# Head maximum kept in PSUM, some residuals and statistics moved to ScalarE, and row factors sent in one transfer

## The diff under test

The maximum of the head rows is written into PSUM (`top_ps`) in place of SBUF. For samples 5, 6 and 7 the residual no longer comes from a matmul: ScalarE writes scale times x plus bias into the bank (`res`), and `proj` adds onto it. The statistics of samples 4 and 6 are two ScalarE passes over x with an accumulated output (`statsum`, `statsq`) and four small GpSimd operations (`statfin`) in place of four `bn_stats` and a `bn_aggr` on VectorE. The three parts of a row factor go out in one transfer once the last part is there, and the DRAM layout changes with it. The step lists of all five engines are new.

```diff
-RES_ON_PE = [0, 1, 2, 3, 4, 5, 6, 7]
+RES_ON_PE = [0, 1, 2, 3, 4]
+STATS_ON_ACT = [4, 6]
...
-ROW_AT, START_AT, CHAN_AT = 104, 241, 242
+ROW_AT, START_AT, CHAN_AT, TOP_AT = 104, 241, 242, 245
...
 ORDER = {
     "PE": """
...
-        erow.7.3 urow.7.1 resp.7.0 urow.7.2 proj.7.0 resp.7.1 proj.7.1 urow.7.3 resp.7.2 resp.7.3 proj.7.2
-        proj.7.3
+        erow.6.0 heads.7 proj.5.0 proj.5.1 rowmax.7 erow.6.1 urow.6.0 sums.7 proj.5.2 urow.6.1 erow.7.0
+        erow.7.1 proj.5.3 proj.6.0 erow.7.2 erow.7.3 proj.6.1 urow.7.0 urow.7.1 proj.6.2 proj.6.3 urow.7.2
+        proj.7.0 proj.7.1 urow.7.3 proj.7.2 proj.7.3
     """,
     "ACT": """
...
+        expc.0.0 lnc.0.1 biasw.1 expc.0.1 sq.1.0 cw.1.0 devsq.2 statsum.4 rstd.2 sq.1.1 cw.1.1 biasw.2
+        statsq.4 sq.2.0 cw.2.0 lnc.1 exph.0 expc.1 chs.0 cw.2.1 sq.2.1 statsum.6 lnd.0 devsq.3 statsq.6
...
+        chs.6 lng.5.0 relu.4.0 relu.4.1 lnd.6 expg.5.0 lng.5.1 relu.4.2 relu.4.3 res.5.0 expg.5.1 res.5.1
+        relu.5.0 relu.5.1 lng.6.0 res.5.2 exph.7 expg.6.0 chs.7 lng.6.1 res.5.3 lnd.7 relu.5.2 res.6.0
+        expg.6.1 relu.5.3 res.6.1 lng.7.0 lng.7.1 res.6.2 res.6.3 expg.7.0 expg.7.1 lng.7.2 res.7.0 res.7.1
+        lng.7.3 expg.7.2 res.7.2 expg.7.3 res.7.3
     """,
     "DVE": """
-        stats.0 stats.1 mr.0 stats.2 cum.0.0 mr.1 stats.3 cum.0.1 stats.4 ratio.0.0 cum.1.0 mr.2 ratio.0.1
-        stats.5 max.0 cum.1.1 maxh.0 cum.2.0 ebias.0 stats.6 d.0 mr.3 cum.2.1 lnu.0 ratio.1 a.0.0 stats.7
+        stats.0 mr.0 stats.1 stats.2 cum.0.0 mr.1 cum.0.1 stats.3 ratio.0.0 ratio.0.1 stats.5 mr.2 cum.1.0
+        max.0 cum.1.1 maxh.0 ebias.0 stats.7 cum.2.0 ratio.1 a.0.0 d.0 lnu.0 cum.2.1 max.1 scan.0.0 maxh.1
...
     "SP": """
...
-        outu.6.0 stacku.5 outu.6.1 outu.6.2 stacku.6 store.1 store.2 store.3 store.4 store.5 store.6
+        oute.1 stacke.1 outu.1 stacku.1 oute.2 outu.2 stacke.2 stacku.2 oute.3 stacke.3 outu.3 store.0
+        oute.4 stacku.3 stacke.4 store.1 outu.4 stacku.4 oute.5 stacke.5 outu.5 store.2 stacku.5 oute.6
+        stacke.6 outu.6 stacku.6 store.3 store.4 store.5 store.6 storeh.7.0 storeh.7.1 storeh.7.2 storeh.7.3
...
-        top = sb("top", [C, N])
+        top_ps = head_ps[:, TOP_AT:TOP_AT + 1]
...
-            def e_part_out(n, p):
...
-                sp.dma_start(bounce[0, n % 2, p].rearrange("r j c -> j r c"), parts_e[n % 2][:, p, :]).then_inc(e_out[n], 16)
+            def e_parts_out(n):
+
+                sp.wait_ge(e_lo_done, n + 1)
+                for i in [i for i in DMA_SAMPLES if i < n and i % 2 == n % 2][-1:]:
+                    sp.wait_ge(e_stacked[i], 16)
+                sp.dma_start(bounce[0, n % 2], parts_e[n % 2][:, :, :]).then_inc(e_out[n], 16)
...
-                sp.dma_start(stack_e[n % 2][:, :, :], bounce[0, n % 2].rearrange("p r j c -> (p r) j c")).then_inc(e_stacked[n], 16)
+                sp.dma_start(stack_e[n % 2][:, :, :], bounce[0, n % 2].rearrange("(j r) p c -> (r p) j c", j=4)).then_inc(e_stacked[n], 16)
...
-                pe.wait_ge(mv_done, hi)
+                pe.wait_ge(mv_done, sum(i < hi for i in STATS_ON_DVE))
+                if any(i < hi for i in STATS_ON_ACT):
+                    pe.wait_ge(shift_done, 4 * sum(i < hi for i in STATS_ON_ACT))
...
+            def sum_of_x(n):
+
+                act.wait_ge(x_loaded[n], 16)
+                act.activation(wt[n][:, :], xt[n][:, :], ACT.Identity, bias=xt[n][:, 0:1], scale=-1.0,
+                               accum_out=shift_sum[:, n:n + 1]).then_inc(sum_done, 1)
+
+            def sum_of_squares(n):
+                act.wait_ge(sum_done, STATS_ON_ACT.index(n) + 1)
+                act.activation(wt[n][:, :], xt[n][:, :], ACT.Square, bias=xt[n][:, 0:1], scale=-1.0,
+                               accum_out=shift_sq[:, n:n + 1]).then_inc(sq_sum_done, 1)
...
+            def shifted_stats(n):
+
+                i = STATS_ON_ACT.index(n)
+                pool.wait_ge(sum_done, i + 1)
+                pool.tensor_scalar(shift_mean[:, n:n + 1], shift_sum[:, n:n + 1], 1.0 / TV, 1.0, ALU.mult,
+                                   ALU.mult).then_inc(shift_done, 1)
...
             def max_of_head(n):
                 dve.wait_ge(row_done, n + 1)
-                dve.reduce_max(top[:, n:n + 1], row_ps, axis=AX.X).then_inc(top_done, 1)
+                dve.reduce_max(top_ps, row_ps, axis=AX.X).then_inc(top_done, 1)
...
-                dve.scalar_tensor_tensor(out=ebias[:, n:n + 1], in0=top[:, n:n + 1], scalar=c_row[:, :],
+                dve.scalar_tensor_tensor(out=ebias[:, n:n + 1], in0=top_ps, scalar=c_row[:, :],
```

More of the change, by code:

```diff
@@ new lines @@
+        fill.2.1 fill.2 fill.2 fill.2.1 mean.0 fill.2.1 var.0 fill.2.1 bias.0 wide.0.0 mean.1 fillh.0.2
+        var.1 wide.0.1 fill.2.1 bias.1 wide.1.0 fillh.0.2 mean.2 var.2 wide.1.1 heads.0 bias.2 wide.2.0
+        rowmax.0 mean.3 wide.2.1 sums.0 erow.0.0 wide.3.0 heads.1 var.3 erow.0.1 rowmax.1 wide.3.1 bias.3
+        sums.1 mean.4 urow.0.0 var.4 wide.4.0 heads.2 urow.0.1 rowmax.2 bias.4 wide.4.1 erow.1.0 sums.2
+        resp.0.0 proj.0.0 erow.1.1 resp.0.1 wide.5.0 proj.0.1 resp.0.2 proj.0.2 urow.1.0 heads.3 wide.5.1
@@ new lines @@
+        rowmax.3 urow.1.1 resp.0.3 resp.1.0 erow.2.0 proj.0.3 proj.1.0 sums.3 erow.2.1 resp.1.1 proj.1.1
+        wide.6.0 resp.1.2 urow.2.0 proj.1.2 resp.1.3 heads.4 proj.1.3 urow.2.1 rowmax.4 resp.2.0 wide.6.1
+        erow.3.0 sums.4 proj.2.0 erow.3.1 resp.2.1 proj.2.1 wide.7.0 heads.5 resp.2.2 urow.3.0 rowmax.5
+        proj.2.2 resp.2.3 proj.2.3 urow.3.1 sums.5 resp.3.0 erow.4.0 proj.3.0 resp.3.1 erow.4.1 wide.7.1
+        proj.3.1 resp.3.2 proj.3.2 urow.4.0 heads.6 rowmax.6 resp.3.3 urow.4.1 proj.3.3 erow.5.0 resp.4.0
@@ L70 @@
[L70 to L79, removed]
@@ L80 @@
-        lng.6.1 relu.5.3 lnd.7 expg.6.1 lng.7.0 expg.7.0 lng.7.1 lng.7.2 expg.7.1 lng.7.3 expg.7.2 expg.7.3
+        devsq.0 rstd.0 scalewa.0 biasw.0 cw.0.0 devsq.1 sq.0.0 rstd.1 scalewa.1 sq.0.1 lnc.0.0 cw.0.1
+        expc.0.0 lnc.0.1 biasw.1 expc.0.1 sq.1.0 cw.1.0 devsq.2 statsum.4 rstd.2 sq.1.1 cw.1.1 biasw.2
+        statsq.4 sq.2.0 cw.2.0 lnc.1 exph.0 expc.1 chs.0 cw.2.1 sq.2.1 statsum.6 lnd.0 devsq.3 statsq.6
+        cw.3.0 sq.3.0 rstd.3 lnc.2 exph.1 cw.3.1 biasw.3 lng.0.0 chs.1 expc.2 devsq.4 sq.3.1 lnd.1 expg.0.0
@@ new lines @@
+        rstd.4 lng.0.1 sq.4.0 cw.4.0 expg.0.1 biasw.4 exph.2 lnc.3 chs.2 cw.4.1 sq.4.1 expc.3 relu.0.0 lnd.2
+        lng.1.0 cw.5.0 sq.5.0 expg.1.0 relu.0.1 lng.1.1 relu.0.2 cw.5.1 expg.1.1 lnc.4 exph.3 relu.0.3
+        relu.1.0 sq.5.1 chs.3 expc.4 lnd.3 relu.1.1 lng.2.0 sq.6.0 cw.6.0 expg.2.0 relu.1.2 lng.2.1 lnc.5
+        expg.2.1 exph.4 expc.5 chs.4 relu.1.3 sq.6.1 lnd.4 cw.6.1 relu.2.0 relu.2.1 sq.7.0 lng.3.0 cw.7.0
+        expg.3.0 lng.3.1 exph.5 relu.2.2 expg.3.1 chs.5 relu.2.3 lnc.6 relu.3.0 expc.6 lnc.7.0 lnd.5 lng.4.0
@@ L81 @@
+        relu.3.1 expc.7.0 expg.4.0 sq.7.1 lng.4.1 cw.7.1 relu.3.2 expg.4.1 exph.6 relu.3.3 lnc.7.1 expc.7.1
+        chs.6 lng.5.0 relu.4.0 relu.4.1 lnd.6 expg.5.0 lng.5.1 relu.4.2 relu.4.3 res.5.0 expg.5.1 res.5.1
+        relu.5.0 relu.5.1 lng.6.0 res.5.2 exph.7 expg.6.0 chs.7 lng.6.1 res.5.3 lnd.7 relu.5.2 res.6.0
+        expg.6.1 relu.5.3 res.6.1 lng.7.0 lng.7.1 res.6.2 res.6.3 expg.7.0 expg.7.1 lng.7.2 res.7.0 res.7.1
+        lng.7.3 expg.7.2 res.7.2 expg.7.3 res.7.3
     """,
     "DVE": """
-        stats.0 stats.1 mr.0 stats.2 cum.0.0 mr.1 stats.3 cum.0.1 stats.4 ratio.0.0 cum.1.0 mr.2 ratio.0.1
@@ new lines @@
+        mr.3 ebias.1 a.0.1 cum.3.0 scan.0.1 d.1 ratio.2 lnu.1 cum.3.1 mr.4 max.2 maxh.2 ebias.2 cum.4.0
+        a.1.0 d.2 scan.1.0 a.1.1 ratio.3 lnu.2 scan.1.1 max.3 cum.4.1 maxh.3 cum.5.0 ebias.3 a.2.0 scan.2.0
+        a.2.1 d.3 scan.2.1 ratio.4 lnu.3 cum.5.1 max.4 maxh.4 ebias.4 cum.6.0 a.3.0 d.4 ratio.5 lnu.4
+        scan.3.0 a.3.1 max.5 scan.3.1 maxh.5 ebias.5 cum.6.1 cum.7.0 d.5 a.4.0 scan.4.0 a.4.1 ratio.6 lnu.5
+        scan.4.1 max.6 ratio.7.0 maxh.6 cum.7.1 ebias.6 a.5.0 scan.5.0 a.5.1 d.6 scan.5.1 lnu.6 ratio.7.1
@@ L93 @@
+        a.6.0 max.7 scan.6.0 maxh.7 a.6.1 ebias.7 scan.6.1 d.7 lnu.7 a.7.0 a.7.1 scan.7.0 scan.7.1 final.6.0
+        a.7.2 final.6.1 scan.7.2 a.7.3 final.6.2 final.6.3 scan.7.3 final.7.0 final.7.1 y.7.3 final.7.2
+        final.7.3
     """,
     "POOL": """
-        biaso.0 sel.0 resid.0 rstd1.0 sel.1 sel.2 biaso.1 const.0 sel.3 resid.1 scalewa.2 rstd1.1 biaso.2
-        minus.0 scalewa.3 erest.0 scalewa.4 resid.2 resid.3 scalewa.5 rstd1.2 elo.0 urest.0 ulo.0 erest.1
-        elo.1 rstd1.3 biaso.3 rstd1.4 resid.4 minus.1 urest.1 resid.5 y.0.0 y.0.1 ulo.1 scalewa.6 biaso.4
@@ L98 @@
[L98 to L102, removed]
+        const.0 rstd1.0 sel.0 sel.1 scalewa.2 statfin.4 biaso.0 sel.2 resid.0 minus.0 scalewa.3 resid.1
@@ new lines @@
+        biaso.1 sel.3 biaso.2 erest.0 rstd1.1 elo.0 rstd1.2 scalewa.4 rstd1.3 urest.0 biaso.3 ulo.0
+        scalewa.5 minus.1 statfin.6 erest.1 elo.1 rstd1.4 urest.1 y.0.0 scalewa.6 biaso.4 resid.2 ulo.1
```

(55 more changed lines are left out.)

40 lines of the change are left out of this document (11 added, 29 removed).

## The computation

```python
def _gn(v, G=32, eps=1e-5):                      # group norm, no affine part
    ...
w = einsum('nctv,oc->notv', _gn(x), Wa) + ba     # 128 -> 128 channels, T*V = 1600 positions
w_sq = w * w                                     # 8 heads of 16 channels
denom = maximum(cumsum(w_sq, positions), 1e-12)
tmp = sum(w_sq / denom + denom_bias, channels of the head) * temp
Pi = softmax(tmp, positions)
dots = cumsum(w_sq * Pi) / (cumsum(Pi) + 1e-8)
y = -(w * Pi) * (1 / (1 + dots))
y = einsum('nctv,oc->notv', y, Wp) + bp + _gn(x)
out = x + relu(y)
```

## The kernel as it stood

| what | value |
|---|---|
| time, median of 3 runs (lowest, highest) | 152.41 us (151.38, 153.03) |
| profiled execution: time, span of its slowest core | 152.34 us, 150.8 us |
| spans of the 8 cores | 147.6 to 150.8 us |
| busy: PE, VectorE (DVE), ScalarE (ACT), GpSimd (POOL) | 126.7, 121.3, 102.7, 82.2 us |
| chain that ended last, by engine | PE 52%, DVE 16%, issue 14%, ACT 9%, DMA 4% |

### One profiled run, no edit

One profiled execution on the slowest core, in us unless ns is written; L12 is line 12 of the kernel. 1 busy time (PEld: TensorE's weight loads), 2 busy tenths in 40 slices (PEclk: granted clock), 3 DMA queues, 4 the chain that ended last, 5 costly groups with the idle time before them and its releaser, 6 DMA issues.

```text
span 150.8 us, 3441 instructions; the slowest of 8 cores (147.6 to 150.8 us)
## 1 busy us (share of the span) xinstructions
PE 126.7 (84%) x973; PEld 82.8 (55%) x973; DVE 121.3 (80%) x157; ACT 102.7 (68%) x167; POOL 82.2 (54%) x106
## 2 busy tenths in 40 slices
PE   5158786986699799976998999998999999999950
PEld 2043643654577596743765647646656665667620
DVE  0337878899969998979999999999978879499540
ACT  3002539858969757999989999999875786715400
POOL 0000392120750135631699699679979699995900
PEclk9999999999959857999999999999999999999999
DMA  3999999100000012003211421431443259150096
GB/s 84 235 311 290 327 357 324 58 7 0 2 0 4 0 41 58 15 17 78 59 29 29 98 53 43 98 74 47 183 128 69 65 208 421 68 215 7 20 406 228
DMA packets 9826, 17.94 MB, mean 119 GB/s; under 512 B 5488, under 2 KB 7536, under 8 KB 9808
## 3 DMA queue, kind: packets, MB, share of 16 engines
q1 hardware_dynamic: 9808, 17.72, 36.8%
HBM read 9.33 MB, written 8.40 MB: 118 GB/s over the span
## 4 chain that ended last, share of the span: by engine, by line
PE 52%; DVE 16%; issue 14%; ACT 9%; DMA 4%; DVEq 1%; ACTq 0%; SPq 0%
PE w_unit L502 13%; PE out_unit L609 10%; PE out_unit L618 10%; DVE g L927 5%; PE scan_unit L553 5%; DMA x<-in_x 4%; PE scan_unit L542 3%; DVE cum L866 3%; PE out_unit L442 2%; PE head_ps L519 2%; DVE bn L847 2%; ACT g L667 2%; DVE cum L874 2%; ACT cum L682 2%; PE head_ps L442 1%
## 5 line engine op out<-in xcount | busy, mean ns | idle before, releaser
L502 PE MATMUL w_unit<-x,wa_scaled 128*128 128x512 f32 (+1 forms) x64 | 31.9, 631 | 5.3 <-ACT w L673 3.7
L825 POOL TENSOR_TENSOR w<-w,r 128x800 f32<-128x800 f32 (+1 forms) x17 | 31.7, 1867 | 6.7 <-ACT r L722 6.7
L609 PE MATMUL out_unit<-x,residual 128*128 128x400 f32 x64 | 27.4, 514 | 0.0
L618 PE MATMUL out_unit<-w,wp_neg 128*128 128x400 f32 x64 | 26.7, 511 | 0.2 <-POOL w L825 0.2
L502 PEld LDWEIGHTS w_unit<-x,wa_scaled 128*128 128x128 f32 x64 | 13.4, 230 | 17.6 <-issue 17.2
L847 DVE BATCH_NORM_STATS2 bn<-x 128x6 f32<-128x400 f32 x32 | 16.1, 563 | 8.4 <-DMA x<-in_x 8.3
L830 POOL TENSOR_TENSOR w<-w,x 128x800 f32<-128x800 f32 x12 | 22.6, 1884 | 0.1
L714 ACT ACTIVATE scan_unit<-g,s_chan 128x800 f32<-128x800 f32 (+1 forms) x18 | 15.5, 860 | 5.8 <-DVE g L927 5.0
L667 ACT ACTIVATE g<-w_unit,bias_w 128x800 f32<-128x800 f32 x16 | 14.8, 925 | 6.2 <-PE w_unit L502 6.0
L722 ACT ACTIVATE r<-scan_unit 128x800 f32<-128x800 f32 (+1 forms) x18 | 13.8, 766 | 7.5 <-PE scan_unit L553 5.4
L927 DVE TENSOR_TENSOR_SCAN g<-g,spare_ps 128x800 f32<-128x800 f32 (+1 forms) x10 | 16.2, 1623 | 1.0 <-DVE g L917 0.9
(11 more groups left out here) (72 smaller groups left out, 185.0 us busy)
## 6 DMA issues: line engine op xcount, KB each, us to landing
x<-in_x SPq DMA_DIRECT2D x7, 800.0 KB, 14.1
out<-w SPq DMA_DIRECT2D x7, 800.0 KB, 5.2
bounce<-parts_e SPq DMA_DIRECT2D x18, 50.0 KB
stack_e<-bounce SPq DMA_DIRECT2D x6, 150.0 KB, 2.3
bounce<-parts_u SPq DMA_DIRECT2D x18, 50.0 KB
stack_u<-bounce SPq DMA_DIRECT2D x6, 150.0 KB, 2.4
x<-in_x SPq DMA_DIRECT2D x2, 400.0 KB, 4.8
out<-w SPq DMA_DIRECT2D x4, 200.0 KB, 4.5
```

Source lines behind the costliest of these rows:

```text
L502: mm = nc.tensor.matmul(w_unit[:, lo:hi], wa_scaled[n][:, :], xt[n][:, h * HALF + lo:h * HALF + hi], start=True, stop=True)
L609: nc.tensor.matmul(z_at(n, c)[:, lo:hi], residual[n][:, :], xt[n][:, at + lo:at + hi], start=True, stop=False, skip_group_check=True)
L618: mm = nc.tensor.matmul(z_at(n, c)[:, lo:hi], wp_neg[:, :], wt[n][:, at + lo:at + hi], start=False, stop=True, skip_group_check=True)
L825: pool.tensor_tensor(chunk(wt[n], n, c), chunk(wt[n], n, c), chunk(rt[n], n, c), ALU.mult).then_inc(y_pool, 1)
```

## Timing with the edit

Change in run time: -1.4%.

| | before | after |
|---|---|---|
| time, median | 152.16 us | 149.73 us |
| ratio to before (95% interval) | | 0.986 (0.982 to 0.990) |
| slowest core's span in the profiled execution | 150.8 us | 147.7 us |
| VectorE's last step ends, median of the 8 cores | 143.8 us | 143.8 us |
| from there to the end of the span, median of the 8 cores | 4.9 us | 2.3 us |

The kernel is 2.4 us faster. Executions in which the cores of one die ran at a lower granted clock and took some per cent longer are left out of every time and ratio here. The last two rows come from the traces of all eight cores, and they are the result in small: on the median core the computation ends at the same time as before, and all of the gain lies behind it, where only the last stores are under way.

What follows compares the result with a forecast made beforehand. The prediction took TensorE as the limit in the last third and VectorE ahead of it. 2 to 3 us from TensorE and 1 to 2 from VectorE, 3 to 5 us off 152.4, gave 148.7 us, range 145.5 to 153.0.

Steps and rivals of the forecast that it cites:

- TensorE's matmuls are worth 2 to 3 us at the end: In the last third, twelve residual chunks leave TensorE, at most 9.4 us, of which only 2 to 3 us were counted.
- VectorE's 4.5 us leave 1 to 2 us: Before 50 us, eight bn_stats leave VectorE, 4.5 us, of which 1 to 2 us were counted as kept.
- ScalarE's passes overrun by 4 us and the time is 154.5 us: Before 40 us, passes overrun ScalarE's idle time by about 4 us; end returns only 2 us; slower by over 1%: 0.18.
- sample 7's own chain: At the end, spreading, scan, ln, exp, product and projection of sample 7 set the time, so TensorE's gain is only 2 to 3 us.
- the single transfer: Sending the row factors at once costs or gives little, since the gather always waited for the last part.
- the one slow exponent bias: On the way of sample 7, the maximum in PSUM may spare this 1.36 us step, so at most that.

## Looking back

### Why the time was predicted and the reason was not

**The main cause.** The measured gain of 2.4 us is the place of one step in GpSimd's list. The addition of x to the second half of sample 5 used to stand behind two products of sample 7, and the stores of samples 5, 6 and 7 wait for it in order on SyncE. With it ahead of them, the time from VectorE's last step to the end of the span fell from 4.9 to 2.3 us on the median core, while the last step itself stayed at 143.8 us. With that one step put back in the changed kernel it took 152.71 us, 0.3% over the kernel before; with that one step moved in the kernel before, and nothing else, it took 149.84 us. Both directions are shown.

**The prediction's time.** It said 148.7 us with a range of 145.5 to 153.0 us, and faster as the likeliest; 149.73 us was measured. Its sum, 3 to 5 us, was made of 2 to 3 us from TensorE and 1 to 2 us from VectorE, both as an earlier end of the computation. That end did not move: the two terms, with the new lists around them, brought 0 on the median core. The gain came from something that the prediction did not name, when the last stores may start, so that the time came out near is luck. The diff of GpSimd's list and the DMA line of the page before (two slices idle, then full to the end) were there to read.

**Why the end did not move.** On the median core sample 7's exponent bias (the step ahead of its exponential) ended at 119.6 us before and at 124.3 us after, 4.7 us later; the stretch from it to VectorE's last step fell from 24.2 to 19.6 us, 4.6 us shorter. So the end of the kernel did get shorter, as the prediction had it, and by more, but it began as much later. Part of this is only order: in TensorE's old list the head sums of sample 7 stand ahead of all of sample 4's output chunks, in the new one behind them, so work that used to lie behind the exponent bias now lies ahead of it. How much of the 4.7 us that is, was not measured.

**"TensorE's matmuls are worth 2 to 3 us at the end."** The work did go: 24 fewer of these matmuls, 10.4 us of busy time by the page (27.4 to 17.0 us), where the prediction had 9.4 us at most. With the twelve residual chunks back on TensorE in the changed kernel it took 153.24 us, 3.5 us more, so inside the new lists the term was if anything too small. But it is worth that only there. In the lists of before, with the early addition already there, the same move raised the ratio from 0.984 to 1.005. A price read off a full engine held in one arrangement of the lists and had the wrong sign in the other. The twelve passes that ScalarE took over cost 682 ns each and not 591, 8.2 us in place of 7.1.

**"VectorE's 4.5 us leave 1 to 2 us."** With the statistics of samples 4 and 6 back on VectorE in the changed kernel it took 156.21 us, 6.5 us more. Yet against the kernel before nothing was kept: on core 1 VectorE was busy 109.5 us in the first 130 us before and 104.7 after (its stretches summed), so 4.8 us less work became 4.8 us more waiting. More than half of it, 2.5 us, is in 50 to 60 us. The trace shows a small candidate there: the second ScalarE pass for sample 6 ends before 45 us, but the last of the small GpSimd operations that finish these statistics starts at 49.9 us. GpSimd had stood idle for 5.48 us, until 47.1 us, for ScalarE's scale of samples 4 and 5, and then had other steps of its list ahead of these. TensorE waited 0.61 us for the result. VectorE's own waits are longer, 2.01 and 1.55 us for TensorE's head sums of sample 2, which stand behind a projection in TensorE's list. Two of the rows (the first with shortest, median, longest ns, first and last start):

```profile
L812 POOL TENSOR_SCALAR mean_var<-shift_sq,shift_mean x2: 293/294/294, 35.0 to 49.9; 128x1 f32<-128x1 f32 x2
...
47.09 0.38 POOL L824 TENSOR_SCALAR wa_scaled<-early,rstd 128x128 f32<-128x128 f32 x1 [5.48 <-ACT rstd L652]
```

This was read and not tested.

**"ScalarE's passes overrun by 4 us and the time is 154.5 us" (the other side).** ScalarE rose from 7.63 to 8.89 us busy in 30 to 40 us and reached 9.91 in 40 to 50 us, and sample 7's exponent bias did come 4.7 us later, near the 4 us that this side had. But with the passes taken out again and their work on VectorE it came a further 6.5 us later, at 130.8 us, and the kernel was slower: the passes cost less than they spare. And behind the exponent bias 4.6 us came back, not 2.

**What the freed TensorE did.** The prediction said that the end would hang on sample 7's own chain; it missed that this chain gets slower when TensorE waits. In 120 to 130 us TensorE fell from 9.95 to 7.39 us busy, and every core then had 3.4 or 6.8 us at 1.2 GHz in place of 2.4 GHz from 125 to 129 us on, where before no core left the full clock between 60 us and the end of the computation. Ahead of the fall TensorE's longest idle gap was 1.1 to 1.7 us, core by core. Filling two of the gaps with eleven empty matmuls kept the full clock, made the stretch behind sample 7's exponent bias 17.8 or 17.9 us on every core, and took the kernel from 0.986 to 0.972 of before. The freed matmuls are not the only reason for the fall: with the residual chunks back on TensorE in the changed kernel, five of the eight cores still fell to 1.2 GHz. The Trainium skill, page "TensorE: Matmul & The Clock Gate", section "HAM oscillation — how this bites in real kernels", tells that a TensorE which waits between its matmuls is put back to the half clock and starts the next batch slow. This case's trace agrees: with the gaps 3.4 or 6.8 us at 1.2 GHz on every core, with the gaps filled none.

**The exponent bias and the single transfer.** The prediction said that the head maximum in PSUM may spare the one slow exponent bias, and it does. Before, sample 7's took 1.14 to 1.80 us on all eight cores, 1.36 us on core 1, and ended with the GpSimd product that ran when it began; with one input in PSUM it took 0.21 us on all eight, with a GpSimd operation of the same length under way. What that is worth in time was not measured alone. In the kernel before with only the addition moved, four cores happened to have no GpSimd operation running and a bias of 0.22 us, and their last step came no earlier than that of the other four. Nor was the single transfer of the row factors measured alone.

What stays open is how the new lists lose ahead of sample 7's exponent bias what the two moves of work bring inside them (3.5 and 6.5 us, which may not be added up). The net of 0 at the end of the computation is shown, its parts are not. In the changed kernel the clock is also at half early on, on five cores from about 8 us, where before two cores of eight had such a dip ahead of 25 us: in the first 100 us the median core had 8.5 us at half clock before and 18.8 after. No run tried what that costs.

### What to carry to other kernels

Look behind the last computation first: if the DMA engines stand idle and then run full to the end, look for a store that was held back, by the in-order list of the engine that issues it or by that of the engine that finishes its data. One step moved there can be worth more than taking microseconds off the busiest engine. In a pipeline of fixed lists, price an offload in the lists that it will run in. And when work leaves TensorE near the end, look at the granted clock of that stretch: a few empty matmuls in a gap can be cheaper than the half clock that follows it.
